# Zero operands for the products that fill TensorE's gaps, other counts of them, and six new ones in the first self-attention

**Profiler page.** How to read it: one execution, slowest core, us unless ns; L and a number is a source line. 1 busy time by engine, 2 the same in 40 slices (tenths; PEclk the granted TensorE clock), 3 DMA queues, 4 the chain that set the end, 5 groups by cost and what they waited for, 6 DMA issues and landing times.

```text
span 358.3 us, 5922 instructions; the slowest of 8 cores (354.6 to 358.3 us)
## 1 busy us (share of the span) xinstructions
PE 330.0 (92%) x2192; PEld 212.0 (59%) x2192; DVE 211.6 (59%) x577; ACT 185.6 (52%) x323; POOL 90.7 (25%) x171
## 2 busy tenths in 40 slices
PE   6899999997999998999999989898998789999986
PEld 4686567765999964444444364665555545556344
DVE  7756557477476668877677334685342646755131
ACT  2484588475554554699999810365333106852010
POOL 7702224855234314001010043500120500011000
PEclk9998799999999999999999989999999999999999
DMA  7999997050000009990000000500000003700000
GB/s 177 313 252 278 344 273 158 3 207 2 1 2 0 2 0 267 321 377 7 2 2 1 2 0 0 193 17 3 0 0 2 0 0 127 270 18 0 2 0 15
DMA packets 12532, 32.56 MB, mean 91 GB/s; under 512 B 1348, under 2 KB 5076, under 8 KB 12248
## 3 DMA queue, kind: packets, MB, share of 16 engines
q1 hardware_dynamic: 12196, 32.17, 29.2%
q10 hardware_dynamic: 308, 0.02, 0.1%
HBM read 32.06 MB, written 0.13 MB: 90 GB/s over the span
## 4 chain that ended last, share of the span: by engine, by line
PE 67%; DVE 16%; ACT 7%; issue 5%; POOL 3%; DVEq 0%; POOLq 0%; ACTq 0%
PE ps L555 9%; PE ps L956 5%; PE ps L1051 4%; PE ps L1282 3%; PE ps L1093 3%; PE ps L853 3%; PE ps L1236 3%; PE ps L981 3%; PE ps L1182 3%; PE ps L1030 2%; PE ps L1064 2%; DVE stats L1780 2%; PE ps L1303 2%; PE ps L1167 2%; PE ps L875 2%
## 5 line engine op out<-in xcount | busy, mean ns | idle before, releaser
L555 PE MATMUL ps<-identr 128*128 128x512 f32 x303 | 94.3, 433 | 8.9 <-POOL sel L2569 2.7
L555 PEld LDWEIGHTS ps<-identr 128*128 128x128 f32 x303 | 53.9, 195 | 28.7 <-issue 3.3
L2123 DVE CUSTOM_DVE_ANT_0 junk<-ps,mask_q 128x512 bf16<-128x512 f32 x64 | 41.2, 688 | 13.1 <-PE ps L1051 13.1
L1672 ACT ACTIVATE px<-ps 128x1024 f32<-128x1024 f32 x32 | 32.7, 1021 | 4.4 <-PE ps L1076 3.3
L1051 PE MATMUL ps<-kx,qt 64*128 64x512 f32 x64 | 24.5, 463 | 1.1 <-ACT qt L1363 0.2
L1076 PE MATMUL ps<-qm,kx 64*128 64x512 f32 x64 | 24.4, 468 | 0.1
L1093 PE MATMUL ps<-px,vx 128*32 128x256 f32 x256 | 20.0, 385 | 0.5 <-ACT px L1672 0.5
L2344 POOL TENSOR_SCALAR ve<-mv 128x1 f32<-128x1 f32 (+1 forms) x16 | 5.5, 343 | 52.5 <-DVE mv L1781 42.8
L1051 PEld LDWEIGHTS ps<-kx,qt 64*128 64x128 f32 x64 | 10.0, 184 | 13.4 <-DVE qst L2123 6.5
L2388 POOL TENSOR_TENSOR u<-sp 128x384 f32<-128x384 f32 x6 | 5.3, 890 | 49.2 <-DVE sp L1992 49.2
L1363 ACT ACTIVATE ps<-maskk 128x1024 f32<-128x1024 f32 x14 | 14.4, 1029 | 3.7 <-DVE qst L2123 3.3
(11 more groups left out here) (358 smaller groups left out, 764.7 us busy)
## 6 DMA issues: line engine op xcount, KB each, us to landing
wg<-in_wg SPq DMA_DIRECT2D x2, 1792.0 KB, 15.4
wu<-in_wu SPq DMA_DIRECT2D x2, 1792.0 KB, 24.1
wdn<-in_wd SPq DMA_DIRECT2D x2, 1792.0 KB, 8.8
mw<-in_mw SPq DMA_DIRECT2D x2, 1552.0 KB, 6.9
dq<-in_dq SPq DMA_DIRECT2D x1, 2816.0 KB, 30.6
gq<-in_gq SPq DMA_DIRECT2D x1, 2752.0 KB, 19.8
uq<-in_uq SPq DMA_DIRECT2D x1, 2752.0 KB, 21.3
rw<-in_rw SPq DMA_DIRECT2D x2, 758.0 KB
```

The lines of the kernel that those rows point to most:

```text
L555: pe.matmul(ps[:, bank, :].rearrange("p (n q) -> p n q", q=P), identr[:, :], identr[:, :].unsqueeze(1).broadcast_to([P, 4, P]), start=True ...
L1672: act.activation(v("px%d" % (j % 4))[:, :, :], ps[:, bank:bank + 2, :], ACT.Exp).then_inc(px_ok.sem, 1)
L2123: dve.tensor_tensor_reduce(v("junk")[:, i % 2, :], ps[:, bank, :], mask, 1.0, -3.0e38, ALU.add, ALU.max, place).then_inc(xm_ok.sem, 1)
```

**Old kernel.**

- time, median of 3 runs: 359.99 us (358.84 to 384.54)
- the profiled execution: 360.03 us
- its span, slowest core (core 0): 358.3 us
- spans of the eight cores: 354.6 to 358.3 us
- TensorE busy: 330.0 us, 92% of the span
- VectorE, ScalarE, GpSimd busy: 211.6, 185.6, 90.7 us
- identity products (line 555): 303, 94.3 us busy, mean 433 ns of one

**Task.**

```
x = x + rat_attention(ln(x), ctx)         # read, causal self-attention of 16 heads, write; then read, gate with ctx, write
x = x + ffn_quantised_low_rank(ln(x))     # 512 -> 1376 -> 512
x = x + cross_attention(ln(x), ctx, ctx)  # 32 heads, 256 queries, 512 keys, mask added
x = x + mixture_of_lora(ln(x))            # 512 -> 512, 8 experts, the best two
x = x + rat_attention(ln(x), ctx)
x = x + mixture_of_lora(ln(x))
x = x + cross_attention(ln(x), ctx, ctx)
x = x + ffn_fake_quantised(ln(x))         # 512 -> 1792 -> 512
```

```
q, k, v = read(x) @ qkv_w;  q, k = rope(q), rope(k)
p = softmax(where(tril, q @ k.T / sqrt(8), -1e30));  o = p @ v
```

**Modification.** The filling products no longer read the identity (128x128 stationary, 128x512 moving) but one column of zeros in a new tile of 8 columns, repeated in both operands with a step of zero. Their counts change at several places of the stream, and new ones appear: two of 256 columns in each of the first three groups of the first self-attention, and two of 512 at each of two places at the end of the first cross-attention.

```
-              ("identr", [P, P], F32R), ("minus", [P, 8], F32R), ("causal", ...
+              ("identr", [P, P], F32R), ("minus", [P, 8], F32R), ("zero", [P, 8], F32R), ("causal", ...
...
             def keep_warm(bank, n):
                 for _ in range(n):
-                    pe.matmul(ps[:, bank, :].rearrange("p (n q) -> p n q", q=P), identr[:, :],
-                              identr[:, :].unsqueeze(1).broadcast_to([P, 4, P]), start=True, stop=True)
+                    pe.matmul(ps[:, bank, :], v("zero")[:, 0:1].broadcast_to([P, P]),
+                              v("zero")[:, 0:1].broadcast_to([P, 4 * P]), start=True, stop=True)
...                                                    # read_in(k)
                 if k == 0:
                     low_turned(k)
-                    keep_warm(3, 2)
+                    keep_warm(3, 4)
                 delta_weights(k)
-                keep_warm(3, 4 if k else 2)
+                keep_warm(3, 5 if k else 3)
                 turn_read(k, 0, 3, 0)
-                keep_warm(3, 2)
+                keep_warm(3, 3)
                 turn_read(k, 0, 3, 1)
                 if k:
-                    keep_warm_until(3, (2, wmc_ok(k, 1)))
+                    keep_warm_until(3, (0, wmc_ok(k, 1)))
...                                                    # attend_all, groups g = 0, 1, 2
                     if g + 2 < NG:
                         scores(2 * g + 4)
+                    for _ in range(2):
+                        pe.matmul(ps[:, 6, S:2 * S], v("zero")[:, 0:1].broadcast_to([P, P]),
+                                  v("zero")[:, 0:1].broadcast_to([P, S]), start=True, stop=True)
                     scores_of_keys(2 * g + 1)
...                                                    # cross
+                    if j == NJ + 1:
+                        keep_warm(4, 2)
                     if j >= 2:
                         values(j - 2)
...
+                keep_warm(4, 2)
                 outputs(NU // 2 - 1)
...                                                    # mixture(k)
-                keep_warm_until(2, (2, x_ok([2, 4][k], 1)), (3, mv_ok(j, 1)))
+                keep_warm_until(2, (5, x_ok([2, 4][k], 1)), (4, mv_ok(j, 1)))
                 for u in units:
-                    keep_warm(2, 1)
+                    keep_warm(2, 1 if u else 3)
                     turn_tile(TILES[k][u], xn_ok(j, u + 1))
...                                                    # GpSimd, constants
+            pool.memset(v("zero")[:, :].bitcast(F32), 0.0)
```

More of the change, by code:

```diff
@@ L129, in sbuf_map @@
     mix = lay(first,
-              ("identr", [P, P], F32R), ("minus", [P, 8], F32R), ("causal", [P, P], F32R), ("ident3", [P, SLOT], BF16),
+              ("identr", [P, P], F32R), ("minus", [P, 8], F32R), ("zero", [P, 8], F32R), ("causal", [P, P], F32R), ("ident3", [P, SLOT], BF16),
               ("sel", [P, SLOT], F32), ("powc", [P, 16], F32),
```

**After the run.** Change in run time: +0.66%.

| | before | after |
|---|---|---|
| time, median | 359.94 us | 362.49 us (362.32 to 362.74) |
| ratio to before | | 1.0066, interval 1.0047 to 1.0086 |
| the profiled execution | 360.03 us | 362.38 us |
| its span, slowest core | 358.3 us | 360.6 us |

The kernel became 0.7% slower; 0.4% faster had been forecast, and 362.49 us lies above the range of 355.8 to 361.0 us. Some executions take much longer, whatever the kernel (the kernel before once took 384.54 us); the ratios leave them out, and on the chip of the first four experiments they were so many (the kernel before took 374.97 us there) that these four are read by single cores.

What follows compares the result with a forecast made beforehand. The prediction took TensorE's nearly full stream as the bound and its granted clock on the slowest core as what could be won: 360.0 - 3.0 (falls) + 1.5 (added products) = 358.5 us, range 355.8 to 361.0 us.

Steps and rivals of the forecast that it cites:

- The falls of the clock are worth about 3.7 us, and filling wins 3 of them: Core 0's three clock falls cost about 3.7 us of the slowest core; filling wins about 3 us there.
- the three places: Where core 0's clock falls to 0.50: near 16 us, self-attention near 36 us, behind the cross-attention near 208 us.
- The six cost up to 0.9 us in a full stream: Self-attention: six products of 256 columns, about 0.15 us each, add up to 0.9 us in a full stream.
- The other counts cost 0.4 + 0.2 us: Four more products in the first read cost perhaps 0.4 us; those ending the cross-attention and ahead of the mixture 0.2.
- Together +1.5 us: All added filling products, in first read, self-attention, cross-attention and ahead of the mixture, lengthen the kernel by 1.5 us.
- Reading zeros leaves the length of a product as it is: All filling products: reading zeros in place of the identity should not change a product's length.
- The rival: Every filled gap: zeros don't count as activity or stream slower, so the clock falls; about 375 us; over 2% slower: 0.06.
- Its 375 us: The rival's time for the whole kernel, from three to five times the 3.7 us lost to clock falls.
- The predicted sum: Whole kernel, slowest core: 360.0 - 3.0 won from clock falls + 1.5 for added products = 358.5 us.

Runs made afterwards that it cites:

- the first four experiments: Changed kernel without the six products (372.87 us); changed kernel with identity everywhere (363.20 us profiled); kernel before with the six alone (363.78 us); kernel before with zeros alone (360.65 us).

**Why the prediction was wrong.**

**The main cause.** The six products of 256 columns in the first self-attention cost more than the rest of the change wins. With them taken out of the changed kernel it took 358.84 us against 360.07 us for the kernel before (ratio 0.9964, interval 0.9938 to 0.9991); with them it took 362.49 us (1.0066). They cost twice. On every core they delay the stream by 1.4 us: a core that keeps the clock takes 356.2 us with them and 354.8 us without. And on a core where TensorE's clock falls to 1.2 GHz in that place, the stretch is 13.7 us with them and 6.8 us without. Such a core stands about 4.2 us above one that keeps the clock (360.3 to 360.6 against 356.2 us), where it stood 2.1 to 2.4 us above with the short stretch (356.9 to 357.2 against 354.8 us). On the slowest core of the two profiles both together make 3.4 us (360.6 against 357.2 us), of the 3.65 us between 358.84 and 362.49 us.

**Which of the six.** The self-attention goes through its heads in four groups, and a pair of the new products stands in each of the first three. With group 0's pair alone the stretch stayed at 6.8 us and the kernel took 359.89 us; with the four of groups 1 and 2 alone it was 13.7 us and the kernel took 362.89 us (1.0067). The pairs of groups 1 and 2 run after the clock has fallen, so they can't prevent that fall. At 1.2 GHz a pair holds the stream for 0.73 us instead of 0.42 us. Group 1's pair costs more than that, because it stands between score products that had run at the same time. At full clock these products and the pair take 1.22 us where the products alone took 0.43 us, and at 1.2 GHz group 1's value products come 6.42 us behind group 0's instead of 5.08 us.

**Point by point.**

- "The falls of the clock are worth about 3.7 us, and filling wins 3 of them": this step failed. It was right for two of the three places. With the new counts the falls at 16 and 208 us are gone on all eight cores, with zeros and with the identity alike, and with the old counts they are there with either operand. But these two carried only part of the 3.7 us: 1.3 to 1.6 us if 2.1 to 2.4 us are taken off for the stretch in the self-attention, and at most 2.4 us by a core of the kernel before that had only those two (357.0 against 354.6 us). There nothing was won, and 1.6 to 2.3 us were lost. The prediction took "products stand near the fall" for "products prevent the fall" and didn't look at which side of the fall they are on: the clock falls near 33 us, and four of the six start later.
- "The six cost up to 0.9 us in a full stream": right in that they are paid on every core, wrong in size, and one part of the mechanism was missing. They cost 1.4 us. The price had been taken as half of a product of 512 columns, at most 0.15 us each. In the trace a pair holds the stream for 0.42 us at 2.4 GHz, nearly as long as two zero products of 512 columns (0.44 us). And group 1's pair costs 0.79 us, as it ends the overlap of the score products around it; those of groups 0 and 2 cost 0.30 and 0.34 us.
- "The other counts cost 0.4 + 0.2 us": nearly. Cores that keep the clock took 354.8 us with zeros and the new counts and 354.0 us with zeros alone, 0.8 us.
- "Together +1.5 us" came close to the +1.6 us measured on cores that keep the clock (354.6 to 356.2 us), but by luck: 1.4 + 0.8 us stood against 0.9 + 0.6 us, and zeros gave back 0.6 us that had been put at nothing.
- "Reading zeros leaves the length of a product as it is": off by a small term, and to the good. Four in a row took 0.87 us with zeros and 0.93 us with the identity (by the chain of waits, both at full clock), and with over 300 of them a core that keeps the clock came from 354.6 down to 354.0 us. The Trainium skill's page "TensorE: Matmul & The Clock Gate" (Part 1, "Wait — 56ns, not 53.3ns?") gives 215.7 ns from start to start for 512 columns at full clock. The trace agrees for zeros, 0.87 / 4 = 0.218 us, and shows 0.233 us for the identity.
- The rival, that zeros don't count as activity or stream slower: refuted as a cause of longer or new falls. With zeros alone put into the kernel before, the falls stood in the same places with the same lengths (6.8 us in the self-attention), and with the identity put back everywhere in the changed kernel the stretch was still 13.7 us. Its 375 us was also near the top of its own multiple: three times 3.7 us would have given about 369 us. The kernel became slower by another way, one the prediction had no price for: a fall made longer by work that was to prevent it.

**The sum as measured**, on the slowest core. Before: 354.6 + 3.7 for its three falls = 358.3 us. After: 354.6 - 0.6 for zeros + 0.8 for the counts + 1.4 for the six = 356.2 us, and + 4.3 for one long stretch = 360.5 us; the trace has 360.6 us. The predicted sum had about 0.7 us in the place of the 4.3 us. The slowest core is at 1.2 GHz for 13.7 us in both kernels, in three falls before (3.4, 6.8 and 3.4 us) and in one after: what the new counts won at two places was lost again in the third.

**What stays open.** First, why the clock comes back after 6.8 us without the pairs of groups 1 and 2 and not with them. In nine kernels' traces 23 cores fell in this place. In the 12 stretches of 6.8 us, group 1's value products had begun 0.8 to 1.8 us before the clock rose. In the 10 stretches of 13.7 us they began at most 0.6 us before that same time after the fall, or behind it, and the clock stayed low. One core had a stretch of only 3.4 us, which ended before any of group 1's. Of the four products, group 1's pair alone runs ahead of that time (in the changed kernel group 2's starts 8.1 us after the fall), so it is likely the one that matters. But no run had it alone, and none moved the value products by other means: this is argued and not shown. Second, how often a core falls in this place. In four executions of the changed kernel 17 of 32 cores took 360.3 us or more; with the identity in its place, in two executions, 5 of 16 cores took 361.3 us or more. With zeros alone three cores of eight fell there, and one of eight in the kernel before. These are too few, and on different chips, to say whether zeros make the fall more frequent.

**What to carry to other kernels.**

A product that is to keep TensorE's clock belongs into a wait ahead of the fall and not into a full stream. The 20 products put mostly into waits removed two falls and cost 0.8 us; the six in the full stream removed none and cost 1.4 us on every core. Look also at what a product parts: put between two sets of small products that run at the same time, it costs its own time and their overlap (0.79 us instead of 0.42 us here). Behind the fall it runs at 1.2 GHz, delays the real work and here doubled the slow stretch. Where many cores run the same program and the falls hit only some of them, read two numbers of every trace, the span of a core that kept the clock (what the added work costs) and the length and number of the falls on the others (what it wins), since the slowest core is the sum of both.

**What the runs showed that had not been expected.**

- In all traces here the stretches at 1.2 GHz ahead of a core's last microseconds are 3.4, 6.8 or 13.7 us long, and no other length was seen. In the self-attention the step from 6.8 to 13.7 us took the cost of a fall from 2.1 to 2.4 us up to about 4.2 us.
- The same program keeps the clock on one core and loses it on the next: without the six, three cores of the profile fell for 6.8 us, one for 3.4 us and four not at all. One timed run of that kernel had no core above 355.0 us and took 357.58 us.
- Two products of 256 columns in a row at 2.4 GHz hold the stream for 0.42 us, about as long as two of 512 with the identity (0.47 us in the chain of waits before).
